# Table loads in two transfers, wider repack groups, and a reordered head in a DLRM interaction kernel

## What was changed

The transfer of each of the nine tables becomes two, of 112 and of 13 partitions. The repacked groups of 23 and 17 rows get one more row each, with zero weights beside it, so that z has 128 rows in use for 126. In the head VectorE makes the first three one-hots and then goes on with split k and one-hot k+3 in turn. The waits for the dense weights (VectorE) and for w2, w3 and the biases (ScalarE) move behind the first pair. The load of the ids of pair 1 moves ahead of the weights, which so wait for the last one-hot of pair 0.

```diff
+EVEN_ROWS = KROWS // 16 * 16
...
-ZROWS = sum(last for _, last in COLUMN_GROUPS)
+GROUP_ROWS = [last + (last in (23, 17)) for _, last in COLUMN_GROUPS]
+ZROWS = sum(GROUP_ROWS)
...
-            return (z[first_row[c]:first_row[c] + hi, 0:hi - lo + 1, begin:end, :, :],
-                    blocks[0:hi, lo - 1:hi, begin:end, :, :])
+            return (z[first_row[c]:first_row[c] + GROUP_ROWS[c], 0:hi - lo + 1, begin:end, :, :],
+                    blocks[0:GROUP_ROWS[c], lo - 1:hi, begin:end, :, :])
...
-                sp.dma_start(table_raw[k], tables[ONEHOT_FIELDS[k]].rearrange("(p t) d -> p t d", t=KTS[k])
-                             ).then_inc(table_loaded[k], 16)
+                table = tables[ONEHOT_FIELDS[k]].rearrange("(p t) d -> p t d", t=KTS[k])
+                for begin, end in ((0, EVEN_ROWS), (EVEN_ROWS, KROWS)):
+                    sp.dma_start(table_raw[k][begin:end, :, :], table[begin:end, :, :]).then_inc(table_loaded[k], 16)
...
             sp.dma_start(dense[:, :], dense_t).then_inc(dense_loaded, 16)
+            sp.wait_ge(onehot_made, K1H)
+            load_ids(1)
             sp.dma_start(w1z[0:ZROWS, :, :], w_pairs).then_inc(w1z_loaded, 16)
...
             sp.dma_start(b2s[:, :], b2).then_inc(tail_weights_loaded, 16)
-            sp.wait_ge(onehot_made, K1H)
-            load_ids(1)
...
                     for k in range(ONEHOT_SLOTS, K1H):
                         make_onehot(s + 1, k, False)
+                if first:
+                    dve.wait_ge(w1ab_loaded, 16)
+                    dve.tensor_tensor(w1d[:, :], w1ab[:, 0, :], w1ab[:, 1, :], ALU.add).then_inc(w1d_ready, 1)
+
+            for k in range(ONEHOT_SLOTS):
+                make_onehot(0, k, True)
             for k in range(K1H):
-                make_onehot(0, k, True)
                 split_table(k)
-
-            dve.wait_ge(w1ab_loaded, 16)
-            dve.tensor_tensor(w1d[:, :], w1ab[:, 0, :], w1ab[:, 1, :], ALU.add).then_inc(w1d_ready, 1)
+                if k + ONEHOT_SLOTS < K1H:
+                    make_onehot(0, k + ONEHOT_SLOTS, True)
+
             over_pairs(dve, step)
...
-                act.wait_ge(table_loaded[k], 16)
+                act.wait_ge(table_loaded[k], 32)
...
                 if not last:
                     fill_features(s + 1)
+                if first:
+                    act.wait_ge(tail_weights_loaded, 64)
...
             place_dense(0)
-            act.wait_ge(tail_weights_loaded, 64)
             over_pairs(act, step)
```

More of the change, by code:

```diff
@@ L177, in bank_blocks @@
                     blocks[0:NEIGHBOURS, :, u, j, col:col + GRAMS_PER_BANK])
-        first_row = [sum(last for _, last in COLUMN_GROUPS[:c]) for c in range(SHIFTS)]
+        first_row = [sum(GROUP_ROWS[:c]) for c in range(SHIFTS)]
         def packed_rows(c, begin, end):
             lo, hi = COLUMN_GROUPS[c]
-            return (z[first_row[c]:first_row[c] + hi, 0:hi - lo + 1, begin:end, :, :],
-                    blocks[0:hi, lo - 1:hi, begin:end, :, :])
+            return (z[first_row[c]:first_row[c] + GROUP_ROWS[c], 0:hi - lo + 1, begin:end, :, :],
+                    blocks[0:GROUP_ROWS[c], lo - 1:hi, begin:end, :, :])
         @block.sync
@@ L619, in pair_weight_rows @@
     at = []
-    for lo, hi in COLUMN_GROUPS:
-        for left in range(hi):
+    for (lo, hi), group_rows in zip(COLUMN_GROUPS, GROUP_ROWS):
+        for left in range(group_rows):
             line = []
```

## What the kernel has to compute

```python
e = jnp.stack([tbl_0[ids[:, 0]], ..., tbl_25[ids[:, 25]]], axis=1)
combined = jnp.concatenate([dense_output[:, None, :], e], axis=1)      # (2048, 27, 128)
interactions = jnp.einsum('bfd,bgd->bfg', combined, combined)
iu, ju = jnp.triu_indices(27, k=1)
z = jnp.concatenate([dense_output, interactions[:, iu, ju]], axis=1)   # 128 + 351
h = jnp.concatenate([z, dense_output], axis=1)                          # 607
h = jnp.maximum(h @ W_top1 + b_top1, 0.0)                               # 512
h = jnp.maximum(h @ W_top2 + b_top2, 0.0)                               # 256
y = h @ W_top3                                                          # 1
```

## Where the time went without the edit

| what | value |
|---|---|
| median of 3 runs | 397.0 us (395.74 to 399.34) |
| the profiled execution | 399.17 us |
| its span | 397.4 us |
| TensorE busy | 349.0 us, 88% |
| VectorE busy | 233.3 us, 59% |
| ScalarE busy | 168.7 us, 42% |
| GpSimd busy | 263.1 us, 66% |
| mean granted clock of TensorE | 0.957 |
| table copies to table_hi start at | 14.65, 19.36, 24.13, 29.76, 34.40, 41.14, 49.61, 56.60, 61.65 us |
| last lookup of pair 0 is copied from | 66.25 us |
| first lookup of pair 1 | 87.14 us |
| first layer of pair 0 | 109.35 us |

### Profiler output for the unedited kernel

The page is one execution under the profiler, slowest core; times in us unless marked ns, Lnnn a source line. Parts: engine busy times, 40 slices in busy tenths (PEclk is TensorE's granted clock), DMA queues, the critical chain, the costliest instruction groups (busy, mean ns, idle before and its releaser), DMA issues.

```text
span 397.4 us, 9874 instructions
## 1 busy us (share of the span) xinstructions
PE 349.0 (88%) x4036; PEld 324.7 (82%) x4036; DVE 233.3 (59%) x213; ACT 168.7 (42%) x361; POOL 263.1 (66%) x278
## 2 busy tenths in 40 slices
PE   0267357669999999999999999999999999999996
PEld 0267357569988998899988998899989988999895
DVE  3577352678564774579275939394848665782020
ACT  1123144523445344454545444544463455345542
POOL 5787777376777777777777777777777777740010
PEclk9995758889999999999999999999999999999999
DMA  5447777224432325232522351235224332310010
GB/s 185 159 157 205 191 196 229 75 58 92 106 116 54 89 68 163 52 74 67 170 53 67 78 172 53 61 84 165 60 53 91 99 126 53 83 48 2 18 23 3
DMA packets 15395, 38.70 MB, mean 97 GB/s; under 512 B 5968, under 2 KB 7484, under 8 KB 14225
## 3 DMA queue, kind: packets, MB, share of 16 engines
q0 software_dynamic: 8768, 17.85, 18.2%
q1 hardware_dynamic: 6609, 20.60, 17.0%
HBM read 35.34 MB, written 0.01 MB: 89 GB/s over the span
## 4 chain that ended last, share of the span: by engine, by line
PE 77%; DMA 10%; SPq 9%; DVE 3%; issue 1%; ACT 1%; DVEq 0%
PE x_bank L466 34%; PE g_bank L505 15%; PE x_bank L537 9%; PE t_bank L480 7%; DMA blocks<-tbl 6%; PE x_bank L552 6%; PE x_bank L525 3%; DMA b2s<-b 3%; SPq L215 2%; SPq L218 2%; DVE onehot L306 2%; PE x_bank L562 2%; SPq L217 1%; SPq L263 1%; PE g_bank L537 1%; SPq L219 1%
## 5 line engine op out<-in xcount | busy, mean ns | idle before, releaser
L277 POOL DMA_INDIRECT rows<-tbl,index x272 | 261.6, 962 | 92.0 <-issue 80.8
L466 PE MATMUL x_bank<-onehot,table_hi 125*128 125x256 f32 x624 | 163.3, 299 | 35.2 <-DVE table_lo L298 34.0
L306 DVE TENSOR_TENSOR onehot<-ids,row_number 125x2048 fp32r<-125x2048 int32 (+1 forms) x72 | 173.0, 2459 | 14.4 <-PE x_bank L466 11.1
L466 PE MATMUL x_bank<-onehot,table_lo 125*128 125x256 f32 x624 | 159.2, 293 | 0.0
L466 PEld LDWEIGHTS x_bank<-onehot,table_hi 125*128 125x128 f32 x624 | 125.8, 202 | 37.4 <-issue 36.9
L466 PEld LDWEIGHTS x_bank<-onehot,table_lo 125*128 125x128 f32 x624 | 126.0, 202 | 0.0
L320 DVE COPY blocks<-g_bank 26x208 f32<-26x208 f32 x128 | 46.6, 364 | 99.9 <-PE g_bank L505 91.1
L404 ACT ACTIVATE features<-x_bank 128x256 f32<-128x256 f32 x72 | 45.5, 632 | 89.2 <-PE x_bank L466 86.3
L505 PEld LDWEIGHTS g_bank<-features 128*58 128x58 f32 x2048 | 59.7, 136 | 16.7 <-issue 8.5
L505 PE MATMUL g_bank<-features 128*58 128x52 f32 x2048 | 63.2, 220 | 9.0 <-DVE blocks L320 3.4
L371 ACT ACTIVATE blocks<-g_bank 26x208 f32<-26x208 f32 x128 | 43.2, 338 | 31.3 <-PE g_bank L505 25.6
(11 more groups left out here) (28 smaller groups left out, 79.4 us busy)
## 6 DMA issues: line engine op xcount, KB each, us to landing
ids<-ids_onehot SPq DMA_DIRECT2D x8, 1152.0 KB
rows<-tbl,index POOLq DMA_INDIRECT x272
blocks<-tbl SPq DMA_DIRECT2D x6, 500.0 KB
blocks<-tbl SPq DMA_DIRECT2D x3, 625.0 KB
dense<-dense_t SPq DMA_DIRECT2D x1, 1024.0 KB, 31.9
w1z<-w_pairs SPq DMA_DIRECT2D x1, 756.0 KB
z<-blocks SPq DMA_DIRECT2D x7, 78.0 KB
hidden<-w_dense SPq DMA_DIRECT2D x1, 512.0 KB, 26.4
```

The lines of the kernel that those rows point to most:

```text
L277: pool.indirect_dma_start(out=rows[u][:, n, :], out_offset=None, in_=tables[GATHER_FIELDS[n]], in_offset=bass.IndirectOffsetOnAxis(ap=inde ...
L306: dve.tensor_tensor(onehot[k % ONEHOT_SLOTS][0:KROWS, :, :], ids[0:KROWS, PAIR * k:PAIR * (k + 1)].unsqueeze(1).broadcast_to([KROWS, KTS[k ...
L466: last_mm = pe.matmul(x_bank[k % 2][:, 0:PAIR], table[0:KROWS, kt, :], onehot[k % ONEHOT_SLOTS][0:KROWS, kt, :], start=kt + part == 0, sto ...
```

## A guess before measuring

The prediction saw the change act on the head, where a serial chain through VectorE and TensorE would set the last lookup. Its terms, 7 - 1.5 - 4 - 0.5 = +1 us, gave 398 us, range 391 to 404.

## Measured

Slower: a run takes 1.8% more time than it did.

The changed kernel takes 405.2 us (401.6 to 406.31, 4 runs) against 397.38 us for the kernel before on the same chip: ratio 1.0179, 95% interval 1.0096 to 1.0262. It became slower, by 7.8 us, and lies above the range of the prediction. (The ratio goes by all executions and is not the quotient of the two medians, 1.020.) The profiled execution took 406.31 us, the slowest of the four, with a span of 404.5 us.

A forecast was written before the change was run, and what follows sets the result against it.

The forecast's parts named there:

- the chain: Head: lookup k, one-hot k+3, split k+1 and lookup k+1 in series; last lookup ends near 73 us, 7 us later.
- a clock that returns now and then: Head: TensorE mostly at 1.2 GHz, with an occasional return to 2.4 GHz giving back 1.5 us.
- in the first pair: After the last lookup: ScalarE no longer waits 4.11 us for small biases, first Gram banks flow, worth 4 us.
- at the end: Kernel's end: the transfer of z, 1.97 us, shortens by 0.5 us with rows that divide better.
- The rounds: Head: six rounds of one-hot, split and lookup, 7.3 us each or 8.4 us with a ten-tile table, 46 us together.
- the last two lookups: End of the head, after the six rounds: two more lookups with their transposes, 6 us.
- Lookup 0: Start of the head: the first lookup still ends near 21.8 us.
- a chain at 2.4 GHz: Head: six rounds take 38 us, last lookup ends near 65.5 us, kernel about 391 us; faster by over 1%: 0.22.

## Afterwards

### Why the prediction missed

The main cause of the slowdown is the order of VectorE's program in the head, before the steady loop. One-hot k+3 needs the slot that lookup k frees, and stands ahead of split k+1, which lookup k+1 needs. So lookup, one-hot, split and next lookup follow each other, six times over, and the last lookup of the first pair ends 8.7 us later (copied from 74.98 us for 66.25 us). With the old order put back alone the changed kernel took 375.7 us for 405.2 us; with only each split moved ahead of the one-hot it took 378.3 us; with the new order alone the kernel before went from 398.1 to 401.4 us.

The prediction had this chain and its place. It added up +1 us (7 us for the chain, less 1.5 for a clock that returns now and then, less 4 in the first pair, less 0.5 at the end) and said 398 us. **The step that failed is what it made of TensorE's clock.** It took 1.5 us off the chain for stretches at 2.4 GHz and put nothing for the low clock behind it. Measured: no lookup of the six rounds ran at the fast pace, 64 Gram matmuls ahead of pair 1 took 3.45 us where 1.92 us is the fast time, and the end grew by 1.5 us at the low clock. The spans grew by 7.1 us and not by 1. Of the 6.1 us between, the chain has 3.2 (1.5 of them the clock), the end 2.0 (1.5 of them the clock) and the first pair 0.8, where without the slow group the gain would have been above the forecast.

VectorE carried out its list as written, and that is the whole mechanism: split 1 had its input at 16.03 us and began at 25.53 us, behind a one-hot that was waiting. The Trainium skill, in "PSUM — Partial Sum Buffer", section "Engine vs sequencer instructions", says that the queues of ScalarE, VectorE and GpSimd are strictly first in, first out; this trace agrees, with those 9.5 us.

**The chain: right in kind, too short.** The prediction put the last lookup at 73 us, 7 us later than before, and 5.5 us later with the 1.5 us of faster clock. It was 8.7 us. The rounds were well sized (46 us forecast; from 22.7 to 69.8 us, 47.1 us, measured), and the last two lookups took 5.2 us for 6. But its own terms, 21.8 + 46 + 6, make 73.8 us and not 73. Lookup 0 ended at 22.7 us for the 21.8 us taken over from before: its split began at 16.44 us behind three one-hots (15.95 us before), and all its 20 matmuls together took 4.62 us, the pace of 1.2 GHz, where in the kernel before the last of them came 0.12 us apart for 0.21. (The column of the granted clock reads 1.00 in this first stretch in both kernels, which does not fit the 0.21 us; the pace is what is measured.) And the 1.5 us did not come: in the chain each lookup of 16 matmuls took 3.5 to 3.8 us and each of 20 took 4.6 us, the pace of 1.2 GHz, until the last two (2.24 and 1.92 us for 16). The granted clock of 40 to 50 us is 0.50.

**The gain in the first pair: 3.2 us for 4 us.** The prediction expected it because ScalarE would no longer wait for the small biases. From the copy of the last lookup to the first lookup of pair 1 it was 20.9 us before and 17.7 us after. ScalarE does not wait 4.11 us for the biases any more, but 64 Gram matmuls at 89.20 us took 3.45 us at a granted clock of 0.50, where the kernel before with only the new order needed 1.92 us at 1.00. That kernel came to 16.2 us with the waits where they were: the later start of the first pair hides the weights by itself, so the gain can be had from the delay alone, without the moved waits.

**The end: 0.5 us of gain forecast, 1.5 us of loss measured.** The prediction had the last transfer of z shorten with rows that divide better. It took 2.00 us for 1.97 us. SyncE issues its seven groups from the widest to the narrowest, and GpSimd had issued the two narrowest over 2 us earlier, so the one that lands last is that of 8 rows, and not one of the two that were widened. Behind it the chain to the end grew from 397.4 - 388.74 = 8.7 us to 404.5 - 394.31 = 10.2 us, because the last products ran at the low clock (2.02, 1.28 and 0.87 us for 1.60, 0.67 and 0.67 us); the granted clock of the last 12.5 us was 0.86, and 1.00 before. Why the clock was low there is not shown.

The terms as measured close: 8.7 - 3.2 + 0.1 (from the first lookup of pair 1 to the last wait, 301.6 us before and 301.7 us after) + 1.5 = 7.1 us, the difference of the spans. They hold for the profiled execution, the slowest of its four. On another chip the same kernel took 402.9 us for 397.6 us, which lies inside the range of 391 to 404 us; the difference between 402.9 and 405.2 us is within what single executions scatter.

**The rival, a chain at 2.4 GHz and 391 us:** it did not occur. TensorE works 4.2 to 6.3 us of every ten between 30 and 60 us, at a mean granted clock of 0.50 to 0.67, and every lookup of the six rounds ran at the pace of 1.2 GHz. The kernel before had 0.50 to 0.75 in the same stretches, so a low clock in the head is not the work of the new order alone. Where VectorE's order lets lookups overlap with one-hots, the granted clock from 17 to 75 us is 0.91 (old order in the changed kernel) for 0.71.

**What the prediction passed over:** it mentions that tables land sooner and gives that no price. Under the chain it has none: order and transfers together took 403.2 us on the kernel before, for 401.4 us with the order alone (on two chips, where the kernel before took 397.6 and 398.1 us). Its worth without the chain is 22.6 us: with only the transfers cut in two the kernel took 375.5 us for 398.1 us. The change holds one part that is worth 22.6 us and one that takes all of it back.

### What to carry to other kernels

When a wait is put earlier in an engine's list, write down for each instruction behind it who needs its result: a wait for consumer k in front of the work for consumer k+1 makes the two engines take turns, whatever their shares of busy time say. Measure the parts of a change one at a time, with and without each other: here one is worth 22.6 us alone and nothing beside the other. This stage, which alternates between two engines, paid twice: a lookup of 16 matmuls in it took 3.5 to 3.8 us, where the last one, at a granted clock of 1.00, took 1.92 us. When a sum gives back time for a clock that may rise, give also the price of one that stays low.

### What the runs showed of the hardware

A table of 125 partitions lands much later in one transfer than in two, of 112 and of 13 partitions. From 10 to 20 us the DMA engines had a busy share of 0.46 at 159 GB/s before, and 1.04 at 257 GB/s (as the profile counts them) with the transfers cut and nothing else changed. The copies of the first three tables, each of which waited for its transfer, started 4.7 and 4.8 us apart before and 2.5 and 2.7 us apart then, and ScalarE's waits for tables fell from 46.4 to 16.8 us. The Trainium skill, in "DMA: Bandwidth & Descriptors", section "Why a DMA increments its semaphore by 16 and not by 1", says that a transfer goes to the largest number of engines, at most 16, that divides the size of the slowest dimension on both its sides. By an estimate from that rule 125 rows use 5 engines, 112 rows 16 and 13 rows 13. The rise of the busy share fits it, though no row here counts the engines of a transfer.

With the chain out of the way the gathers come next. In the changed kernel with the old order the chain of the head runs along GpSimd's queue to a gather that lands at 56.9 us (start us, us, what):

```profile
49.41 0.94 POOL rows L283
50.66 6.22 DMA rows<-tbl,index
56.92 0.91 PE t_bank L488 x3
```

GpSimd's idle time before its last two transfers shrank from 28.3 us before to 9.4 us there. By an estimate from these two numbers some 9 us are left before the gathers bound the whole kernel; no run shows it.
